# Two mixing layers on one core: the gate function on ScalarE, the centred input moved, and the ternary weights made during the convolution

## The chip, the core and the metric

The kernel runs on one core of a Trainium2 chip. Its time is that of one execution on the device in microseconds. The median of three runs is the number that is compared, and the profiled execution is one more run with a time of its own.

## The reference

Four parts follow each other on an input of 16 batches, 256 channels and 512 positions (float32). Layer 0 mixes `x` with a context by a long causal convolution of products of channels, in 32 heads of 8 channels. Then comes a feed-forward block whose weights are ternary and whose activations are rounded to 8 bits:

```python
def _weight_quant(w):
    s = jnp.clip(jnp.mean(jnp.abs(w)), 1e-05)
    q = jnp.clip(jnp.round(w / s), -1.0, 1.0) * s
...
h = _rmsnorm(x, norm_w)
gv = _bitlinear(h, w_gv)
value, gate = jnp.split(gv, 2, axis=-1)
h = value * jax.nn.silu(gate)
h = _bitlinear(h, w_out)
return residual + h
```

Layer 1 is an attention of 16 heads and a routed block of 64 experts with 6 chosen for each row. Neither of the two is touched by the change.

## The kernel before, in words

The 4096 rows are 32 tiles of 128 rows by 512, kept in SBUF as `X` from the end of the first mixing on. The program is a row of stages. Each stage has one instruction stream for each engine, semaphores between them, and ends in a barrier of all engines. No stage overlaps the next.

1. `transpose_in` loads `x` and the context and turns them, so that positions lie on partitions.
2. `ssm_attention` runs over 32 heads. SP loads a strip of the filter for the head (line 281), ACT copies the windows `kw` and `qw` of the head (290, 291), POOL forms products `kv` (306), PE multiplies by the filter (363, 40 matmuls a head, sums in four PSUM banks), DVE multiplies by `qw` and sums (388, 389, 395), and POOL adds what wraps round (317 to 327). `kw` and `qw` have two slots, and ACT waits for a free slot of `qw` until DVE is through with the head two before.
3. `transpose_out` runs over 16 batches: ACT copies a batch out of `qT` (445), PE turns it (457, 8 transposes), DVE adds `x` (473), which SP loads into two slots (437).
4. `ternary_weight` runs twice, as stage `w1` for 8 chunks of 1 MB and as `w2` for 4. SP loads all chunks (580), ACT sums their magnitudes (589), PE and DVE form the scale (607, 628 to 630), and for each chunk DVE scales and rounds (634, by adding 1.5 * 2^23) and clips (635), ACT takes the constant off again and writes bf16 (596), PE turns it (615, 16 transposes), and DVE and ACT copy it to its place (574). Beside `w1`, DVE forms the statistics of the 32 tiles (502 to 510) and at its end the reciprocal deviations (99 to 103, 520 to 534, with the roots on ACT, 539).
5. `bit_ffn` runs over the 32 tiles in a loop of two tiles a turn. PE forms gate and value in four quarters of 512 columns, two PSUM banks each (`up`, 874, 8 matmuls a quarter). ACT takes the tanh of half the gate (822), DVE adds 1 and multiplies by the gate (`gate`, 714), multiplies by the value (`product`, 718) and takes the largest magnitude (`maximum`, 723). The bank pair is free after `product`. After the last quarter DVE forms the scale of the tile (732 to 736) and the front of the tile two ahead: centred and weighted input `u` (696), its largest value (697) and five or six small steps (698 to 703). POOL rounds the hidden values in two passes (792, 797) and then the input of the tile two ahead (781, 785). PE turns the hidden values of the tile before between the second and third quarter (`h_in`, 885), the next input after the fourth (`x_in`, 864), and then multiplies by the second weight matrix for the tile before (`down`, 895, 16 matmuls). ACT copies both from PSUM (833, 827) and scales the residual (838), and DVE adds the output (741).
6. The attention and the routed block follow.

Within one engine the order is as written, so an instruction behind a waiting one waits too. The order of PE in the loop of stage 5 is:

```python
up(n, s, 0)
up(n, s, 1)
h_in(n - 1, 1 - s)
up(n, s, 2)
up(n, s, 3)
x_in(n + 1, 1 - s)
down(n - 1, 1 - s, 0)
down(n - 1, 1 - s, 1)
```

## Time and profile before

| what | value |
|---|---|
| median of 3 runs | 3094.76 us (3092.22 to 3096.63) |
| profiled execution, its own time | 3088.55 us |
| its span in the trace | 3086.9 us |
| busy: PE, DVE, ACT, POOL | 2405.8, 1921.4, 1158.5, 1241.1 us |
| mean granted clock of TensorE, share of full speed | 0.911 |

PE, DVE, ACT, POOL and SP are the five engines (TensorE, VectorE, ScalarE, GpSimd and SyncE), and PEld is the weight load of TensorE. A busy share is the mean over stages that differ, so a stage is read on its own, by its stretch of the time axis (microseconds from the start of the span). In a timeline row several instructions of one kind may be merged; the bracket gives the idle time of the engine ahead of the row and what ended it, as the trace infers it.

### The profile page before, as it was taken

How to read it: one execution, taken by the hardware profiler on the slowest of the kernel's cores; microseconds unless marked ns; L12 is line 12 of the kernel's file. 1: busy time of each engine (PE TensorE's matmuls, PEld its weight loads, DVE VectorE, ACT ScalarE, POOL GpSimd, SP SyncE). 2: the span in 40 equal slices, each digit the busy share in tenths (PEclk: the TensorE clock that was granted, in tenths of full speed). 3: DMA queues.
4: the chain of work that ended last, by engine and by line, in shares of the span. 5: the costliest groups of instructions: out<-in, count | busy, mean ns of one | idle time of the engine just before them, and what ended most of it. 6: DMA issues, size and time to landing. Idle time of an engine off the chain costs nothing. (4 is left out here: it accounts for less than half of the span.)

```text
span 3086.9 us, 39445 instructions
## 1 busy us (share of the span) xinstructions
PE 2405.8 (78%) x10762; PEld 1137.9 (37%) x10796; DVE 1921.4 (62%) x3784; ACT 1158.5 (38%) x1598; POOL 1241.1 (40%) x1609
## 2 busy tenths in 40 slices
PE   5999983378788846998999999998985667289982
PEld 4666652233333321222222222222221445155551
DVE  7888886578888865666666666666661344144441
ACT  5111113533333311555555555555554211023320
POOL 3667650034433313233333333333312567555552
PEclk8999995599999967999999999999997777699996
DMA  6000006298000005455555555655521453399997
GB/s 227 21 23 21 24 27 204 101 302 255 0 0 0 0 21 104 85 103 106 109 114 100 101 110 106 108 108 98 97 54 58 178 228 117 107 269 284 279 262 156
DMA packets 247181, 359.83 MB, mean 117 GB/s; under 512 B 35828, under 2 KB 143860, under 8 KB 245536
## 3 DMA queue, kind: packets, MB, share of 16 engines
q1 hardware_dynamic: 196832, 250.82, 33.4%
q0 software_dynamic: 50240, 107.80, 14.0%
q8 instruction: 40, 0.66, 0.1%
q14 instruction: 69, 0.57, 0.1%
HBM read 195.83 MB, written 195.81 MB: 127 GB/s over the span
## 5 line engine op out<-in xcount | busy, mean ns | idle before, releaser
L1205 DVE TENSOR_REDUCE att_mx<-att_pm 128x1 f32<-128x512 f32 x1024 | 641.3, 685 | 405.1 <-PE att_pm L1401 400.3
L1320 ACT ACTIVATE att_pT<-att_pex 128x1024 f32<-128x1024 f32 x512 | 525.3, 1029 | 461.2 <-PE att_pex L1435 461.1
L1401 PE MATMUL att_pm<-att_ks,att_qs 96*128 96x512 bf16 x1024 | 403.1, 395 | 77.7 <-DVE att_mx L1205 39.6
L1435 PE MATMUL att_pex<-att_qs,att_ks 99*128 99x512 bf16 x1024 | 384.7, 383 | 5.7 <-DMA att_qs<-att_mrow 4.0
L363 PE MATMUL ssm_y<-ssm_kv,ssm_strip 128*128 128x320 f32 x1280 | 354.2, 436 | 30.2 <-POOL ssm_kv L306 29.7
L363 PEld LDWEIGHTS ssm_y<-ssm_kv,ssm_strip 128*128 128x128 f32 x1280 | 241.8, 191 | 142.4 <-POOL ssm_kv L306 45.3
L1234 POOL TENSOR_TENSOR att_pad<-att_zero 128x1 f32<-128x1 f32 x112 | 21.4, 191 | 670.8 <-ACT att_on L1293 552.5
L1418 PE MATMUL att_pav<-att_pT,att_va 128*32 128x512 f32 x2048 | 270.3, 605 | 15.6 <-ACT att_on L1293 13.8
L1401 PEld LDWEIGHTS att_pm<-att_ks,att_qs 96*128 96x128 bf16 x1024 | 99.4, 97 | 487.9 <-DVE att_mx L1205 414.9
L1531 POOL DMA_INDIRECT slot_rows<-route_xr,route_target x192 | 186.6, 972 | 95.3 <-issue 57.1
L822 ACT ACTIVATE ffn_th<-ffn_pg,ffn_chalf 128x512 f32<-128x512 f32 x128 | 88.0, 688 | 283.1 <-PE ffn_pv L874 215.8
L874 PE MATMUL ffn_pg<-w1T,ffn_xqT 128*128 128x512 bf16 x497 | 130.4, 384 | 62.3 <-DVE ffn_hm L718 42.5
L306 POOL TENSOR_TENSOR ssm_kv<-ssm_kw 128x640 f32<-128x640 f32 x128 | 160.2, 1252 | 14.0 <-ACT ssm_kw L291 11.9
L775 POOL TENSOR_TENSOR ffn_pad<-ffn_zero 128x1 f32<-128x1 f32 x128 | 33.5, 262 | 301.1 <-DVE ffn_sc L735 287.2
L395 DVE TENSOR_REDUCE qT<-ssm_terms 128x1024 f32 (+1 forms) x128 | 152.0, 1188 | 0.0
L1820 PE MATMUL moe_pd<-moe_wd,moe_h 64*128 64x512 f32 x256 | 126.8, 615 | 25.8 <-DVE moe_h L1787 25.7
L388 DVE TENSOR_TENSOR ssm_terms<-ssm_y,ssm_qw 128x640 f32<-128x640 f32 x128 | 107.5, 840 | 48.1 <-PE ssm_y L363 40.8
L1812 PE MATMUL moe_pu<-moe_xT,moe_wu 128*128 128x256 f32 x512 | 132.0, 402 | 6.6 <-DMA moe_wd<-in_L_ffn_w_down 5.7
L1744 POOL DMA_INDIRECT out<-moe_y,moe_iy x64 | 98.9, 1545 | 90.8 <-DVE moe_y L1793 27.9
L1278 POOL TENSOR_TENSOR att_prt<-att_qf,att_prt 128x512 bf16<-128x512 f32 x64 | 74.1, 1158 | 151.3 <-ACT att_prt L1313 151.1
L290 ACT COPY ssm_qw<-qT 128x512 f32 x32 | 19.8, 618 | 302.8 <-DVEq L408 302.8
L1435 PEld LDWEIGHTS att_pex<-att_qs,att_ks 99*128 99x128 bf16 x1024 | 98.4, 98 | 94.3 <-issue 35.6
(255 smaller groups left out, 4035.7 us busy)
## 6 DMA issues: line engine op xcount, KB each, us to landing
slot_rows<-ffn_blank SPq DMA_DIRECT2D x8, 4616.0 KB, 45.2
moe_xg<-slot_rows SPq DMA_DIRECT2D x64, 577.0 KB, 11.4
qk_parts<-att_prt SPq DMA_DIRECT2D x64, 384.0 KB, 2.5
att_qs<-qk_parts SPq DMA_DIRECT2D x192, 128.0 KB, 4.4
att_ks<-qk_parts SPq DMA_DIRECT2D x192, 128.0 KB, 7.7
weighted<-att_on POOLq DMA_DIRECT2D x64, 256.0 KB, 4.7
moe_wu<-in_L_ffn_w_up SPq DMA_DIRECT2D x64, 256.0 KB, 8.9
tin_xin<-in_x SPq DMA_DIRECT2D x16, 512.0 KB, 5.6
```

The source lines that it names most:

```text
L306: nc.gpsimd.tensor_tensor(o, a, b, ALU.mult).then_inc(kv_done, 1)
L363: i = nc.tensor.matmul(py[lt][:, half * NBH:(half + 1) * NBH, 0:ND * HD0], strip[:, s, (lt - mt) * P:(lt - mt + 1) * P], kv[:, s, mt, half ...
L395: nc.vector.tensor_reduce(qT[:, lt, :, bass.ds(HD0 * h, HD0)], tm[:, :, 0:HD0, :], AX.X, ALU.add).then_inc(out_done, 1)
L874: i = nc.tensor.matmul(ps[j % 2][:, :], xqT[:, s, k, :], w1T[:, k, col:col + L], start=(k == 0), stop=(k == LT - 1))
L1205: nc.vector.tensor_reduce(mx[:, c:c + 1], pm[c % 2][:, :], AX.X, ALU.max).then_inc(S["mx_out"], 1)
L1320: nc.scalar.activation(pT[:, u % 2, h, :, :], pex[h % 2][:, :, :], ACT.Exp, scale=SCALE).then_inc(S["ex_out"], 1)
L1401: nc.tensor.matmul(pm[c % 2][:, :], qs[0:KS, s, j, q * P:(q + 1) * P], ks[0:KS, s, j, :], start=True, stop=True).then_inc(S["mx_mm"], 1)
L1418: mm = nc.tensor.matmul(pav[32 * i:32 * i + 32, :], va[:, s, 2 * half + k, (GH * g + i) * VW:(GH * g + i) * VW + 32], pT[:, half, i, k, :] ...
L1435: mm = nc.tensor.matmul(pex[h % 2][:, k, :], ks[0:KS + PARTS, s, GH * (u // 2) + h, key * P:(key + 1) * P], qs[0:KS + PARTS, s, GH * (u // ...
L1531: nc.gpsimd.indirect_dma_start(out=rows[:, :], out_offset=bass.IndirectOffsetOnAxis(ap=target[:, g % XR, i, k:k + 1], axis=0), in_=xr[:, g ...
L1812: mm = nc.tensor.matmul(pu[e % 2][:, :], wu[:, e % XB, k, :], xT[:, e % 2, k, :], start=(k == 0), stop=(k == LT - 1))
L1820: mm = nc.tensor.matmul(pd[ST * (e % 2) + j][:, :], h[:, e % 2, j * P:(j + 1) * P], wd[:, e % XB, :], start=True, stop=True)
```

## The change

The two weight stages go. Their loads, sums of magnitudes and rounding move into `ssm_attention`. While heads 0 to 11 run, ACT sums the magnitudes of one chunk a head; after head 13 DVE forms the two scales; while heads 16 to 27 run, ACT multiplies and rounds a chunk (Identity with scale and bias) and takes the sign after the constant is off again (Sign), and SP writes the chunk to DRAM as bf16. All of these loads and stores are issued by SP between the strips, and its loop and that of ACT are written out. In `transpose_out` PE takes `qT` directly, and turns one weight chunk behind each of the batches 2 to 13; the chunks come back from DRAM through two slots on the queue of SP, ACT copies them to their place, and DVE forms the statistics of a batch after it has added the next. `x` has four slots in place of two. A common buffer (`arena`, cut by `Cut`) holds the tiles of the first two stages and then the two weight matrices.

In `bit_ffn` ACT takes Silu with the whole scale, `gate` goes, `product` multiplies it by the value, and two of the small steps of the front go. `centred` (line 696 before) moves behind the third `product` and `largest` (697) behind the fourth.

```diff
+W1C, W2C = F1 // P // 4, F2 // L
+WC = W1C + W2C
+def ssm_attention(nc, kpad, qT, cT, arena, gv, wo, tern, sums_out, scales):
...
+    TOTAL_H, TERN_H = 14, 16
...
+            def weight_in(c, used, value):
+                if value > 0:
+                    sp.wait_ge(used, value)
...
+            for h in range(H0):
+                strip_in(h)
+                if h < WC:
+                    weight_in(h, sum_done, h - 1)
...
+                if TERN_H - 2 <= h < TERN_H - 2 + WC:
+                    c = h - TERN_H + 2
+                    weight_in(c, tern_done, c - 1)
+                if TERN_H < h <= TERN_H + WC:
+                    c = h - TERN_H - 1
+                    sp.wait_ge(tern_done, c + 1)
+                    sp.dma_start(tern[c], wq[:, c % 2, :, :].rearrange("p i d -> p (i d)")).then_inc(tern_out[c % 2], 16)
...
+            def magnitudes(c):
+                act.wait_ge(w_loaded[c % 2], 16 * (c // 2 + 1))
+                nc.scalar.activation(wq[:, c % 2, :, :], wf[:, c % 2, :, :], ACT.Abs, accum_out=sums[:, c:c + 1]).then_inc(sum_done, 1)
+            def ternary(c):
+                act.wait_ge(w_loaded[c % 2], 16 * (WC // 2 + c // 2 + 1))
+                if c == 0:
+                    act.wait_ge(rs_done, 1)
+                    act.wait_ge(biased, 2)
+                if c >= 2:
+                    act.wait_ge(tern_out[c % 2], 16 * (c // 2))
+                w = wf[:, c % 2, :, :]
+                k = int(c >= W1C)
+                nc.scalar.activation(w, w, ACT.Identity, scale=rs[:, k:k + 1], bias=up[:, 0:1]).then_inc(rounded, 1)
+                act.wait_ge(rounded, c + 1)
+                nc.scalar.activation(wq[:, c % 2, :, :], w, ACT.Sign, bias=down[:, 0:1]).then_inc(tern_done, 1)
+            for h in range(H0):
+                windows(h)
+                if h < WC:
+                    magnitudes(h)
+                if TERN_H <= h < TERN_H + WC:
+                    ternary(h - TERN_H)
...
+            def scale():
+                dve.wait_ge(wide_in, 16)
+                ch = Chain(dve, total)
+                nc.vector.tensor_reduce(tot[:, 0:1], wide[:, 0:W1C * P], AX.X, ALU.add)
+                ch.step(nc.vector.tensor_reduce(tot[:, 1:2], wide[:, W1C * P:WC * P], AX.X, ALU.add))
...
+            with dve.Fori(1, TOTAL_H // 2) as g:
+                body(2 * g, 0)
+                body(2 * g + 1, 1)
+            scale()
+            with dve.Fori(TOTAL_H // 2, H0 // 2) as g:
...
+def transpose_out(nc, x, qT, X, ident, identb, tern, w1T, w2T, norm):
...
+            def x_in(n):
+                if n >= XS:
+                    sp.wait_ge(x_done, CT * (n - XS + 1))
+                sp.dma_start(xin[:, n % XS, :, :], x[n].rearrange("(t p) l -> p t l", p=P)).then_inc(xl[n % XS], 16)
+            def w_in(c):
+                if c >= 2:
+                    sp.wait_ge(w_done, 2 * (c - 1))
+                sp.dma_start(wq[:, c % 2, :, :], tern[c].rearrange("p (i d) -> p i d", d=L)).then_inc(wl[c % 2], 16)
+            for n in range(B):
+                x_in(n)
+                if n < 2:
+                    w_in(n)
+                if 0 <= n - FIRST - 1 and n - FIRST + 1 < WC:
+                    w_in(n - FIRST + 1)
...
+            def batch(n):
+                for t in range(CT):
+                    if n >= 2:
+                        pe.wait_ge(x_done, CT * (n - 2) + t + 1)
+                    for lt in range(LT):
+                        i = nc.tensor.transpose(pt[CT * (n % 2) + t][:, lt * P:(lt + 1) * P], qT[:, lt, n, t * P:(t + 1) * P], ident[:, :])
+                    i.then_inc(t_done, 1)
+            def weight(c):
+                pe.wait_ge(wl[c % 2], 16 * (c // 2 + 1))
+                for half in range(2):
+                    if c >= 2:
+                        pe.wait_ge(w_out, 2 * (c - 2) + half + 1)
+                    for j in range(2):
+                        for k in range(4):
+                            i = nc.tensor.transpose(pw[2 * (c % 2) + half][:, j, k, :], wq[:, c % 2, 2 * half + j, k * P:(k + 1) * P], identb[:, :])
+                    i.then_inc(w_done, 1)
+            for n in range(B):
+                batch(n)
+                if 0 <= n - FIRST < WC:
+                    weight(n - FIRST)
...
+            for n in range(B + 1):
+                if n < B:
+                    dve.wait_ge(xl[n % XS], 16 * (n // XS + 1))
                     for t in range(CT):
                         dve.wait_ge(t_done, CT * n + t + 1)
...
+                        nc.vector.tensor_tensor(at(X, CT * n + t), pt[CT * (n % 2) + t][:, :], xin[:, n % XS, t, :], ALU.add).then_inc(x_done, 1)
+                if n > 0:
+                    dve.wait_ge(x_done, CT * n)
+                    norm.tile_stats(dve, CT * (n - 1), n - 1, group=CT)
+            norm.finish_vector(dve)
...
+            def centred(n, s):
+                dve.wait_ge(S["u_free"], n + 1)
+                nc.vector.scalar_tensor_tensor(u[:, s, :], at(X, n), mean[:, bass.ds(n, 1)], g[:, :], ALU.subtract, ALU.mult).then_inc(S["front"], 1)
+            def largest(n, s):
+                dve.wait_ge(S["front"], 5 * n + 1)
+                nc.vector.tensor_reduce(am[:, :], u[:, s, :], AX.X, ALU.max, apply_absolute_value=True).then_inc(S["front"], 1)
...
-                cf.step(nc.vector.tensor_scalar(chalf[:, s:s + 1], cc[:, s:s + 1], 0.5, None, ALU.mult))
-                cf.step(nc.vector.tensor_tensor(kappa[:, s:s + 1], chalf[:, s:s + 1], cc[:, s:s + 1], ALU.mult))
-            def gate(n, s, j):
+            def product(n, s, j):
...
-                nc.vector.scalar_tensor_tensor(sg[:, j % 2, :], th[:, j % 2, :], 1.0, pg[j % 2][:, :], ALU.add, ALU.mult).then_inc(S["th_free"], 1)
-            def product(n, s, j):
-                dve.wait_ge(S["th_free"], 2 + 4 * n + j + 1)
-                nc.vector.tensor_tensor(hm[:, s, j, :], sg[:, j % 2, :], pv[j % 2][:, :], ALU.mult).then_inc(S["vg_free"], 1)
+                nc.vector.tensor_tensor(hm[:, s, j, :], th[:, j % 2, :], pv[j % 2][:, :], ALU.mult).then_inc(S["vg_free"], 1)
...
             def body(n, s):
-                gate(n, s, 0)
+                ahead = type(n) is not int or n < NT - 2
+                product(n, s, 0)
                 if type(n) is not int or n >= 2:
                     back(n - 2, s)
-                product(n, s, 0)
-                gate(n, s, 1)
                 maximum(n, s, 0)
                 product(n, s, 1)
-                gate(n, s, 2)
                 maximum(n, s, 1)
                 product(n, s, 2)
-                gate(n, s, 3)
+                if ahead:
+                    centred(n + 2, s)
                 maximum(n, s, 2)
                 product(n, s, 3)
+                if ahead:
+                    largest(n + 2, s)
                 maximum(n, s, 3)
                 scales(n, s)
-                if type(n) is not int or n < NT - 2:
+                if ahead:
                     front(n + 2, s)
...
-            def tanh(n, s, j):
+            def silu(n, s, j):
                 act.wait_ge(S["vg_done"], 4 * n + j + 1)
-                act.wait_ge(S["th_free"], 4 * n + j + 1)
-                act.wait_ge(S["front"], 7 * n + 6)
-                nc.scalar.activation(th[:, j % 2, :], pg[j % 2][:, :], ACT.Tanh, scale=chalf[:, s:s + 1]).then_inc(S["th_done"], 1)
+                act.wait_ge(S["vg_free"], 4 * n + j + 1)
+                act.wait_ge(S["front"], 5 * n + 5)
+                nc.scalar.activation(th[:, j % 2, :], pg[j % 2][:, :], ACT.Silu, scale=cc[:, s:s + 1]).then_inc(S["th_done"], 1)
```

## Rows read from the trace of the kernel before

**Rows 1.** Windows by stage: stretch, length, busy by engine, PEclk, DMA share, GB/s

```profile
70.00:457.00 387.00, 354.23 (x1280) 241.79 (x1280) 337.46 (x385) 56.05 (x128) 264.29 (x512) 0.99 0.08 22
...
457.00:505.00 48.00, 30.70 (x128) 24.33 (x128) 20.62 (x32) 16.64 (x16) 0.22 (x1) 0.54 0.57 175
```

**Rows 2.** Timeline, one convolution head: start us, length us, what, idle before

```profile
253.25 11.01 PE L363 MATMUL ssm_y<-ssm_kv,ssm_strip 128*128 128x320 f32 x40 [0.54 <-POOL ssm_kv L306]
...
264.30 0.84 DVE L388 TENSOR_TENSOR ssm_terms<-ssm_y,ssm_qw 128x640 f32<-128x640 f32 x1 [0.86 <-PE ssm_y L363]
...
266.14 0.62 ACT L290 COPY ssm_qw<-qT 128x512 f32 x1 [9.79 <-DVEq L408]
```

**Rows 3.** Groups by line, weight stages: count, busy us, mean ns, idle before

```profile
L589 ACT ACTIVATE w_wq<-w_wf 128x2048 bf16<-128x2048 f32 x12 | 22.9, 1910 | 28.8 <-DMA w_wf<-in_L_ffn_w_gv 20.1 <-DMA w_wf<-in_L_ffn_w_out 8.7
...
L634 DVE TENSOR_SCALAR w_t<-w_wf,w_rs 128x2048 f32<-128x2048 f32 x12 | 15.4, 1279 | 0.1
```

**Rows 4.** Timeline, transposes back and the two weight stages

```profile
459.48 1.96 PE L457 MATMUL tout_pt<-ident,tout_qs 128*128 128x128 f32 x8 [6.45 <-ACT tout_qs L445]
...
462.15 1.29 DVE L473 TENSOR_TENSOR X<-tout_pt,tout_xin 128x512 f32 x2 [5.35 <-DMA tout_xin<-in_x]
...
505.82 2.47 DVE L502 BATCH_NORM_STATS2 w_stats<-X 128x6 f32 x4
...
508.86 0.17 DVE L510 COPY w_mv<-w_mv 128x8 f32 x1
...
547.78 1.89 PE L615 MATMUL w_pt<-identb,w_wq 128*128 128x128 bf16 x16 [1.94 <-ACT w_wq L596]
...
565.21 0.17 DVE L520 COPY mean<-w_mv 128x32 f32<-128x32 f32 x1
...
571.87 1.92 SPq L580 DMA_DIRECT2D w_wf<-in_L_ffn_w_out  x4
...
576.62 1.91 ACT L589 ACTIVATE w_wq<-w_wf 128x2048 bf16<-128x2048 f32 x1 [7.29 <-DMA w_wf<-in_L_ffn_w_out]
...
605.09 0.33 SPq L679 DMA_DIRECT2D ffn_g<-in_L_ffn_norm_w  x1
```

**Rows 5.** Groups by line on PE in the feed-forward stage, 605 to 1113 us

```profile
L874 PE MATMUL ffn_pg<-w1T,ffn_xqT 128*128 128x512 bf16 x497 | 130.4, 384 | 62.3 <-DVE ffn_hm L718 42.5 <-PE ffn_po L895 17.5 <-ACT ffn_xqT L827 1.8
...
L885 PE MATMUL ffn_ph<-identb,ffn_hq 128*128 128x128 bf16 x512 | 34.9, 222 | 15.7 <-POOL ffn_hq L797 15.7
```

**Rows 6.** Timeline on PE, one feed-forward tile and one late hand-over

```profile
873.07 1.03 PE L874 MATMUL ffn_pg<-w1T,ffn_xqT 128*128 128x512 bf16 x4 [0.40 <-PE ffn_po L895]
...
877.10 1.06 PE L885 MATMUL ffn_ph<-identb,ffn_hq 128*128 128x128 bf16 x16 [0.41 <-POOL ffn_hq L797]
...
879.52 0.81 PE L874 MATMUL ffn_pg<-w1T,ffn_xqT 128*128 128x512 bf16 x3 [1.36 <-DVE ffn_hm L718]
...
888.47 1.03 PE L874 MATMUL ffn_pg<-w1T,ffn_xqT 128*128 128x512 bf16 x4 [0.80 <-PE ffn_po L895]
...
1091.09 1.02 PE L874 MATMUL ffn_pg<-w1T,ffn_xqT 128*128 128x512 bf16 x4 [0.30 <-PE ffn_ph L885]
```

**Rows 7.** Groups by line on DVE and ACT in the feed-forward stage

```profile
L714 DVE SCALAR_TENSOR_TENSOR ffn_sg<-ffn_th,ffn_pg 128x512 f32<-128x512 f32 x128 | 87.7, 685 | 57.7 <-PE ffn_pv L874 44.4 <-ACT ffn_th L822 8.7 <-DVE ffn_kappa L703 3.6
...
L697 DVE TENSOR_REDUCE ffn_am<-ffn_u 128x1 f32<-128x512 f32 x32 | 22.0, 686 | 1.1
...
L822 ACT ACTIVATE ffn_th<-ffn_pg,ffn_chalf 128x512 f32<-128x512 f32 x128 | 88.0, 688 | 283.1 <-PE ffn_pv L874 215.8 <-DVE ffn_u L696 61.1 <-DVE ffn_chalf L702 6.1
...
L822 ACT ACT_TABLE_LOAD x1 | 1.3, 1283 | 0.0
```

**Rows 8.** View of the tile ffn_u: ns min/median/max, first and last start

```profile
L696 DVE SCALAR_TENSOR_TENSOR ffn_u<-X,mean,ffn_g x32: 751/2348/2353, 608.6 to 1070.5; 128x512 f32<-128x512 f32 x32
```

**Rows 9.** Timeline, from the scale of a tile (DVE) to its rounded values (POOL)

```profile
872.07 0.21 DVE L735 TENSOR_SCALAR ffn_sc<-ffn_r,ffn_kappa 128x1 f32<-128x1 f32 x1
...
875.07 1.89 POOL L797 TENSOR_SCALAR ffn_hq<-ffn_t 128x2048 bf16<-128x2048 f32 x1
```

More of the change, by code:

```diff
@@ L117, with __init__, __call__, transpose_in @@
 ROWS = HD0 + WRAPPED
[L120 removed]
+ARENA = 12288
+class Cut:
+    def __init__(self, buf):
+        self.buf, self.at = buf, 0
+    def __call__(self, *shape):
+        n = math.prod(shape)
+        v, self.at = self.buf[:, self.at:self.at + n], self.at + n
+        names = "abcd"[:len(shape)]
+        return v.rearrange(f"p ({' '.join(names)}) -> p {' '.join(names)}", **dict(zip(names, shape)))
+def transpose_in(nc, x, ctx, ssm, D, kpad, ident, qT, cT, arena):
     XS, CS, NS, RS = 6, 4, 4, 2
@@ L266, in ssm_attention @@
         spill_step, spilled, added = st.sem("spill_step"), st.sem("spilled"), st.sem("added")
+        w_loaded, tern_out = st.sems("w_loaded", 2), st.sems("tern_out", 2)
+        sum_done, sum_out, wide_in, total, rs_done, rounded, tern_done, biased = (
+            st.sem(n) for n in ("sum_done", "sum_out", "wide_in", "total", "rs_done", "rounded", "tern_done", "biased"))
         block = st.block()
@@ L274, in _, with strip_in @@
         def _(sp):
-            with sp.Fori(0, H0 // 2) as g:
-                for s in range(2):
-                    src = kpad[bass.ds(2 * g + s, 1), 1:1 + L]
-                    src = bass.AP(tensor=src.tensor, offset=src.offset, ap=[[1, P], [1, L]])
-                    sp.wait_ge(strip_free, 2 * g + s + 1)
-                    sp.dma_start(strip[:, s, :], src).then_inc(sl[s], 16)
+            def strip_in(h):
+                sp.wait_ge(strip_free, h + 1)
+                src = kpad[h:h + 1, 1:1 + L]
+                src = bass.AP(tensor=src.tensor, offset=src.offset, ap=[[1, P], [1, L]])
+                sp.dma_start(strip[:, h % 2, :], src).then_inc(sl[h % 2], 16)
@@ L283, in _, with windows @@
+            for slot in range(2):
+                sp.wait_ge(tern_out[slot], 16 * WC // 2)
         @block.scalar
         def _(act):
-            with act.Fori(0, H0 // 2) as g:
-                for s in range(2):
-                    h = 2 * g + s
-                    for src, dst, free, done in ((cT, kw, kw_free, kw_done), (qT, qw, qw_free, qw_done)):
-                        act.wait_ge(free, h + 1)
-                        nc.scalar.copy(dst[:, s, :, 0:HD0], head(src, h)).then_inc(done, 1)
-                        nc.scalar.copy(dst[:, s, :, HD0:WRAP], head(src, h)[:, :, 0:WRAP - HD0]).then_inc(done, 1)
+            def windows(h):
+                for src, dst, free, done in ((cT, kw, kw_free, kw_done), (qT, qw, qw_free, qw_done)):
+                    act.wait_ge(free, h + 1)
+                    nc.scalar.copy(dst[:, h % 2, :, 0:HD0], head(src, h)).then_inc(done, 1)
+                    nc.scalar.copy(dst[:, h % 2, :, HD0:WRAP], head(src, h)[:, :, 0:WRAP - HD0]).then_inc(done, 1)
```

254 lines of the change are left out of this document (87 added, 167 removed).

## The prediction

> **What bounds the kernel now.** The sum is made against the profiled execution, 3088.55 us; it lies 6.2 us under the median of the runs shown, 3094.76, so the change in time is worked out on the one and taken off the other. About 6 us (0.2%) is what a measurement of this kernel can tell from no change.
>
> Since no stage overlaps the next, I read the windows by stage first and then, in each stage that the change touches, the timeline and the groups of waits. The page's chain shows only the experts at the end, which the change leaves alone.
>
> The convolution, 387 us, is bound by PE: 354 us busy at a granted clock of 0.99 [rows 1], and PE stands still only some 0.5 us between heads [rows 2]. ACT is busy 56 us of the 387 [rows 1] and idle 9.79 us of each head, until DVE frees a window slot [rows 2]. DVE has to wait for PE too, 0.86 us there [rows 2].
>
> From the first add of the transposes back (462.15) to the first load of the feed-forward (605.09) lie 143 us [rows 4]. The transposes ran at a granted clock of 0.54 and moved 175 GB/s, with PE busy 31 us of 48 [rows 1]: no engine is full, DVE waits for `x` [rows 4].
>
> In the feed-forward I read PE tile by tile. One tile took 15.40 us, from 873.07 to 888.47, and in it PE waited 0.41 us for rounded values from POOL and 1.36 us for a product of DVE [rows 6]. Over the stage these two waits are 15.7 and 42.5 us [rows 5]. The first product is late because DVE is still at the front of the tile two ahead, where the centred input takes 2348 ns in most tiles and 751 ns at best [rows 8].
>
> **The change, part by part.**
>
> *Weights beside the convolution.* ACT gets one pass of 1.91 us a head in 12 heads [rows 3], and in 12 others two passes; Identity with two pointers and Sign are not in the trace, I take 2 us each, near that row. Below 1.9 us a pass nothing speaks for; a pass of double length would be 3.8. That is 2 to 4 us against 9.79 us of idleness a head [rows 2], so it costs nothing. The cover would be gone if a pass waited for its load: SP issues the load behind the strip of its head, and behind a 1 MB load ACT started 4.75 us after its issue (571.87 to 576.62) [rows 4]; 4.75 + 2.1 is still under 9.79. The windows of the next head are queued behind it on ACT, and POOL waits for those. The rounding loads come two heads ahead. SP itself is late for a strip only if it waits over a head for ACT. The scales add two reductions and a few small steps to DVE, once. From 0.69 us for 512 values [rows 7] I work out about 2.8 us; DVE makes it good from its waits of 0.86 us a head, since PE needs its banks a whole head later. I take +1, between 0 and +2.8. No row makes a gain likely here, as PE's work stays.
>
> The Trainium skill, page "ScalarE: Activation LUTs", section "Rules for kernel authors", would have plain multiplies and adds on VectorE and not on ScalarE. The trace agrees as to length, 1279 ns for the scale-and-round pass on DVE and 1910 ns for a pass of as many values on ACT [rows 3]; if the passes lay on the path, the sum would lose 12 x 0.63 = 7.6 us by the rule, and it loses nothing by the idle row.
>
> *Transposes back, with weights and statistics.* PE needs 1.96 us a batch and 1.89 us a chunk [rows 4], 3.85 us where both come. DVE needs 1.29 us for the two adds and about 2.0 for the statistics of two tiles (half of 2.47, and the 0.74 us of small steps up to 509.03) [rows 4], 3.3 us together. ACT has four copies a chunk and is the least busy. The loads bind the batches another way: SP issues a chunk when PE is through with the one two before, and the next `x` is queued behind that wait. With two slots, a landing of 6.0 us with its issue (above the 4.75 of the load shown, since `x` shares the queue) and 1.89 us on PE, a chunk takes (6.0 + 1.9)/2 = 3.95 us. So 12 batches at 3.95 and 4 at 3.3 make 60.6 us from the first add, 462.15 to 522.8. The last steps of the statistics and the stage change took 6.66 us (565.21 to 571.87) [rows 4], which gives 529.4 for the next stage's first load instead of 605.09: -75 us. Bounds: with DVE alone as the limit (16 x 3.3) it is -83; if 14.7 MB (8.4 of `x`, 6.3 of weights) move at the 175 GB/s of this stage [rows 1], 84 us from 457, it is about -56.
>
> *Feed-forward.* DVE loses 128 gates of 685 ns and two small steps a tile, and the centred input comes at a time when POOL has long done with the hidden values, so 751 ns instead of 2348 [rows 7, 8]. That is over 4 us of 15.4, and DVE is then far from the bound. PE is: 15.40 less 0.41 and less what of 1.36 exceeds the 0.30 that PE needs for its own hand-over anyway [rows 6] leaves 13.9 us a tile. So the gain is not DVE's but the waits of PE: 42.5 - 31 x 0.30 = 33.2 us, and of the 15.7 us about 5 (0.41 in every other tile is 6; the first and last tile keep theirs) [rows 5, 6]. I take -38 us. Silu is not in the trace; I take tanh's 688 ns [rows 7], the same shape from PSUM; double that would still leave ACT under 10 us a tile.
>
> What is late next is the hidden path: from the last quarter's matmuls over ACT, DVE and POOL to the next `h_in`. It came 0.41 us late in the tile shown. The change takes one gate off it (0.69), puts the largest value of the next tile in front of the last maximum (+0.69) and the centred input behind the third product, where DVE would have waited for the fourth quarter anyway. Rounding follows in 4.68 us (872.28 to 876.96) [rows 9], part of it contention with the centred input, which is now gone. PE's request comes no earlier counted from the last quarter, since nothing between them shrinks. I make it 0.3 to 0.6 us in time.
>
> *Sum:* +1 - 75 - 38 = -112 us, 2976.6 for the profiled execution and **2983** for the median. All other stages keep their time.
>
> **Rivals.**
>
> A. *The hidden path takes the place of the wait removed.* If `largest` and `centred` lie on it in full (0.69 + 0.75) or the centred input still meets POOL (2.35), `h_in` comes about 0.8 us late in 31 tiles: +25, 3008. For it: the path is already late by 0.41 [rows 6]. Against: the gate that goes is as long as what comes.
>
> B. *Transfers bind the transposes back.* At 175 GB/s the gain there is 56 in place of 75: 3002. For it: `x` and chunks share one queue, and a late chunk holds the next `x`. Against: those 175 GB/s were two slots waiting, not a full queue [rows 1, 4].
>
> C. *Silu and the copies need different tables.* The stage has one table load of 1283 ns [rows 7]. Four switches a tile would be 5.1 us on ACT, and the second pair of quarters comes some 1.9 us later by my estimate (two loads less the 0.7 us that ACT waits there now); most hides under PE's 13.9, about 0.7 us a tile does not: +22, 3005. Against: tanh ran between copies and Identity with one load. The Trainium skill, page "ScalarE: Activation LUTs", section "Table sets: the hidden batching unit", says that cheap functions such as copy and identity stand in every set; no run here shows it for Silu.
>
> D. *Slower than before: windows come late in the convolution, and PE loses its clock.* If a load or a DRAM store holds ACT over 9.8 us a head, POOL's products and PE wait. PE stood at 0.99 with gaps of 0.5 us, and at 0.54 where it was idle a third of the time [rows 1, 2]. At the lower level, 1.2 GHz, a head's 11.0 us double; 11 of the 24 heads with weights would eat the 112 us, and all 24 give 3247. Against: the 9.79 us of room and a landing of 4.75 [rows 2, 4]. The Trainium skill, page "TensorE: Matmul & The Clock Gate", Part 1, has it that throttling is the default and activity releases it; the trace agrees in these two stages.
>
> **How the numbers follow.** The forecast gets 0.66, A 0.15, B 0.10, C 0.05, D 0.04. Low end: -83 and -49 (all 58 us of waits less 9 of hand-overs), 2963. High end: A together with a part of B, 3012; this leaves out D and the sums of A and B in full, with the corners of the bounds. All cases but D are faster by far over 6 us. So faster 0.95, same 0.02, slower 0.03 (D at fewer heads could end near zero).
>
> **What would show it.** The convolution should keep about 387 us with ACT's idle time cut to 5 to 8 us a head and PE's clock at 0.99. From the first add to the first load of the feed-forward should be 67 us, with DVE and PE both over 80% busy. A feed-forward tile should take 13.9 us, with a wait of 0.3 before the third quarter, the centred input near 751 ns, and the wait for rounded values near zero. A wait of 0.5 us or more for rounded values in each tile would show A; DVE or PE waiting for loads in the transposes, B; more than two table loads, C. The forecast is wrong if the convolution grows by over 5 us, or if DVE still holds PE in the feed-forward.

## The result, and the profile after

The changed kernel takes 2971.19 us (median of 4 runs, 2966.75 to 2976.65), against 3095.05 us for the kernel before beside it. The ratio is 0.9602, 95% interval 0.9584 to 0.9619. The profiled execution took 2966.75 us, span 2965.1 us, at a mean granted clock of 0.923 (0.911 before).

The windows by stage, of the convolution, the transposes back with the weights, and the feed-forward (stretch, its length, busy time and count of PE, PEld, DVE, ACT and POOL, granted clock, DMA share, GB/s):

```profile
68.00:456.00 388.00, 353.85 (x1280) 241.54 (x1280) 340.35 (x393) 127.90 (x176) 264.53 (x512) 0.99 0.35 105
456.00:516.50 60.50, 34.37 (x320) 29.21 (x320) 50.28 (x163) 25.00 (x50) 0.00 (x0) 0.78 0.67 244
516.50:985.00 468.50, 398.23 (x2190) 186.11 (x2191) 280.13 (x659) 190.24 (x258) 187.66 (x259) 0.97 0.33 102
```

In the convolution PE's busy time is that of [rows 1] and its clock is still 0.99, while ACT's busy time went from 56 to 127.9 us. The two weight stages are gone. The transposes that took them in run at 0.78 and 244 GB/s instead of 0.54 and 175.

Stage by stage, read as from one first instruction to the next, the two profiled executions differ by -121.8 us of span: start -0.9, convolution -0.1, transposes and weights -87.4 (142.9 to 55.5), feed-forward -46.7 (508.2 to 461.5), attention **+13.0** (1237.1 to 1250.1), routing +4.5, experts -4.2, the rest 0. The attention's code wasn't touched.

*Convolution.* The timeline of two heads that round a chunk on ACT:

```profile
251.90 11.01 PE L445 MATMUL ssm_y<-arena 128*128 128x320 f32 x40 [0.54 <-POOL arena L388]
...
263.93 11.00 PE L445 MATMUL ssm_y<-arena 128*128 128x320 f32 x40 [1.02 <-issue]
265.21 0.62 ACT L348 COPY arena<-qT 128x512 f32<-128x512 f32 x1 [5.06 <-DVEq L490]
...
266.04 2.10 ACT L364 ACTIVATE ssm_wf<-ssm_wf,ssm_up,ssm_rs 128x2048 f32<-128x2048 f32 x1
268.17 2.00 ACT L366 ACTIVATE ssm_wqf<-ssm_wf,ssm_down 128x2048 bf16<-128x2048 f32 x1
```

The two passes take 2.10 and 2.00 us, and ACT still waits 5.06 us for DVE to free its slot, where it waited 9.79 [rows 2]. PE's 11.0 us a head are unchanged.

*Transposes.* The timeline of DVE, from one batch to the next:

```profile
487.99 1.29 DVE L602 TENSOR_TENSOR X<-tout_pt,tout_xin 128x512 f32<-128x512 f32 x2
489.21 0.69 DVE L631 BATCH_NORM_STATS2 tout_stats<-X 128x6 f32<-128x512 f32 x1
...
490.81 0.17 DVE L639 COPY tout_mv<-tout_mv 128x4 f32<-128x4 f32 x1
491.01 1.29 DVE L602 TENSOR_TENSOR X<-tout_pt,tout_xin 128x512 f32<-128x512 f32 x2
```

No row has an idle time ahead of it. A batch takes 491.01 - 487.99 = 3.02 us, which is DVE's own work, and 16 of them are 48.3 us of the 55.5. The group of the adds, from 461 to 511 us, says the same for the whole stretch:

```profile
L602 DVE TENSOR_TENSOR X<-tout_pt,tout_xin 128x512 f32<-128x512 f32 x32 | 20.6, 686 | 7.6 <-DMA tout_xin<-in_x 7.2
```

5.8 of the 7.2 us of waiting for `x` is the one wait ahead of the first add.

*Feed-forward.* The timeline of PE over one tile, with POOL's last pass over the hidden values, and PE's groups over the stage:

```profile
733.26 1.04 PE L909 MATMUL ffn_pg<-arena,ffn_xqT 128*128 128x512 bf16 x4 [0.40 <-PE ffn_po L930]
...
734.34 1.90 POOL L832 TENSOR_SCALAR ffn_hq<-ffn_t 128x2048 bf16<-128x2048 f32 x1
...
736.72 1.06 PE L920 MATMUL ffn_ph<-identb,ffn_hq 128*128 128x128 bf16 x16
738.06 1.03 PE L909 MATMUL ffn_pg<-arena,ffn_xqT 128*128 128x512 bf16 x4 [0.28 <-PE ffn_ph L920]
...
741.99 0.38 PE L899 MATMUL ffn_px<-identb,ffn_xq 128*128 128x128 bf16 x4 [0.30 <-PE ffn_pv L909]
742.76 3.61 PE L930 MATMUL ffn_po<-arena,ffn_hqT 128*128 128x512 bf16 x16 [0.39 <-PE ffn_px L899]
747.13 1.03 PE L909 MATMUL ffn_pg<-arena,ffn_xqT 128*128 128x512 bf16 x4 [0.76 <-PE ffn_po L930]
```

```profile
L909 PE MATMUL ffn_pg<-arena,ffn_xqT 128*128 128x512 bf16 x512 | 134.1, 385 | 27.1 <-PE ffn_po L930 16.8 <-PE ffn_ph L920 9.0 <-ACT ffn_xqT L862 1.4
...
L920 PE MATMUL ffn_ph<-identb,ffn_hq 128*128 128x128 bf16 x512 | 34.9, 223 | 6.8 <-POOL ffn_hq L832 6.8
```

The tile takes 13.87 us (747.13 - 733.26) instead of 15.40 [rows 6]. Both are the longer of two kinds that take turns: the tile behind each takes 13.53 us now (747.13 to 760.66) and took 15.06 (888.47 to 903.53), so either kind lost 1.5 us. The 42.5 us that PE waited for DVE [rows 5] are gone, with 9.0 us of PE's own hand-over in their place; the wait for rounded hidden values fell from 15.7 to 6.8 us, two waits at the start and the end. All waits that are left in a tile are of PE for PE. The groups of ACT and DVE have the two new forms:

```profile
L857 ACT ACTIVATE ffn_th<-ffn_pg,ffn_cc 128x512 f32<-128x512 f32 x128 | 88.0, 687 | 246.2 <-PE ffn_pv L909 246.2
...
L857 ACT ACT_TABLE_LOAD x1 | 1.3, 1283 | 0.0
...
L730 DVE SCALAR_TENSOR_TENSOR ffn_u<-X,mean,ffn_g 128x512 f32<-128x512 f32 x32 | 23.9, 746 | 4.8 <-DMA ffn_g<-in_L_ffn_norm_w 4.7
```

Silu takes 687 ns and needs one table load, with copies between its passes. The centred input takes 746 ns on average, where it took 2348 in most tiles [rows 8].

### The profile page after: what moved, and what is told of

The parts are those of the page before. It is cut to its first block and busy times, and to the rows that moved or that the text cites. A ratio compares the mean times of both kernels' runs of the same rounds, so it can differ in the third digit from the quotient of the medians.

```text
span 2965.1 us, 38525 instructions
## 1 busy us (share of the span) xinstructions
PE 2395.6 (81%) x10792; PEld 1129.7 (38%) x10792; DVE 1750.9 (59%) x3568; ACT 1176.3 (40%) x1618; POOL 1231.7 (42%) x1609
## 5 line engine op out<-in xcount | busy, mean ns | idle before, releaser
L1422 PE MATMUL att_pm<-att_ks,att_qs 96*128 96x512 bf16 x1024 | 406.3, 398 | 80.6 <-DVE att_mx L1226 41.8
L445 PE MATMUL ssm_y<-arena 128*128 128x320 f32 x1280 | 353.8, 436 | 31.2 <-POOL arena L388 28.6
L445 PEld LDWEIGHTS ssm_y<-arena 128*128 128x128 f32 x1280 | 241.5, 191 | 143.2 <-POOL arena L388 42.2
L1439 PE MATMUL att_pav<-att_pT,att_va 128*32 128x512 f32 x2048 | 272.4, 608 | 15.7 <-ACT att_on L1314 13.9
L857 ACT ACTIVATE ffn_th<-ffn_pg,ffn_cc 128x512 f32<-128x512 f32 x128 | 88.0, 687 | 246.2 <-PE ffn_pv L909 246.2
L751 DVE TENSOR_TENSOR ffn_hm<-ffn_th,ffn_pv 128x512 f32<-128x512 f32 x128 | 87.3, 682 | 156.0 <-ACT ffn_th L857 156.0
L388 POOL TENSOR_TENSOR arena<-arena 128x640 f32<-128x640 f32 x128 | 160.2, 1252 | 16.6 <-ACT arena L349 14.8
L909 PE MATMUL ffn_pg<-arena,ffn_xqT 128*128 128x512 bf16 x512 | 134.1, 385 | 27.1 <-PE ffn_po L930 16.8
L477 DVE TENSOR_REDUCE qT<-arena 128x1024 f32 (+1 forms) x128 | 152.2, 1190 | 0.0
L470 DVE TENSOR_TENSOR arena<-ssm_y,arena 128x640 f32<-128x640 f32 x128 | 107.5, 840 | 45.6 <-PE ssm_y L445 38.0
L810 POOL TENSOR_TENSOR ffn_pad<-ffn_zero 128x1 f32<-128x1 f32 x128 | 24.7, 193 | 263.7 <-DVE ffn_sc L768 250.5
L909 PE MATMUL ffn_pv<-arena,ffn_xqT 128*128 128x512 bf16 x512 | 132.7, 382 | 0.0
```

Source lines behind the costliest of these rows:

```text
L388: nc.gpsimd.tensor_tensor(o, a, b, ALU.mult).then_inc(kv_done, 1)
L445: i = nc.tensor.matmul(py[lt][:, half * NBH:(half + 1) * NBH, 0:ND * HD0], strip[:, s, (lt - mt) * P:(lt - mt + 1) * P], kv[:, s, mt, half ...
L470: nc.vector.tensor_tensor(straight, y, shifted, ALU.mult)
L477: nc.vector.tensor_reduce(qT[:, lt, :, bass.ds(HD0 * h, HD0)], tm[:, :, 0:HD0, :], AX.X, ALU.add).then_inc(out_done, 1)
L909: i = nc.tensor.matmul(ps[j % 2][:, :], xqT[:, s, k, :], w1T[:, k, col:col + L], start=(k == 0), stop=(k == LT - 1))
L1422: nc.tensor.matmul(pm[c % 2][:, :], qs[0:KS, s, j, q * P:(q + 1) * P], ks[0:KS, s, j, :], start=True, stop=True).then_inc(S["mx_mm"], 1)
```

## The experiments

The table has all profiled executions, in us. "Falls" are stretches of the attention in which TensorE's granted clock goes to half and comes back, counted in windows of 2 us, without the first and last 130 us of the stage. "DVE" is by how many instructions VectorE's program is longer than that of the kernel before, counted in the traces with each loop once and without branches and instructions that only wait for or set a semaphore. A time from one run is marked 1.

| kernel | convolution | transposes, weights | feed-forward | attention | falls | DVE | kernel's time |
|---|---|---|---|---|---|---|---|
| before | 387.8 | 142.9 | 508.2 | 1237.1 | 0 | 0 | 3095.05 |
| after | 387.7 | 55.5 | 461.5 | 1250.1 | 5 | +60 | 2971.19 |
| before_again | 388.0 | 142.8 | 510.3 | 1244.4 | 2 | 0 | 3092.07 (1) |
| after_again | 387.6 | 55.5 | 461.3 | 1250.8 | 8 | +60 | 2968.44 (1) |
| ffn_only | 388.2 | 143.0 | 462.4 | 1254.7 | 7 | -40 | 3060.23 |
| weights_only | 386.9 | 55.9 | 512.0 | 1240.2 | 1 | +100 | 3005.49 |
| centred_back | 387.8 | 55.5 | 461.4 | 1247.9 | 5 | +60 | 2970.49 |
| gate_kept | 387.3 | 55.5 | 505.2 | 1241.6 | 2 | +100 | 3001.87 |
| tout_no_stats | 387.5 | 46.7 | 462.4 | 1238.6 | 2 | -51 | 2950.57 (1) |
| tout_two_x | 387.9 | 56.6 | 460.7 | 1244.4 | 5 | +60 | 2964.47 (1) |
| forty_more | 389.2 | 55.6 | 462.4 | 1239.9 | 1 | +100 | 2955.47 |
| late_ffn | 387.8 | 55.5 | 432.7 | 1251.1 | 8 | +60 | 2937.14 (1) |
| late_both_forty | 361.1 | 55.5 | 432.8 | 1241.2 | 0 | +100 | 2902.33 |
| five_passes | 390.2 | 55.5 | 460.4 | 1247.6 | 5 | +60 | 2968.54 (1) |

**The halves, and both kernels again.** ffn_only is the kernel before with the new feed-forward alone, weights_only the changed kernel with the old one (the edit turned round). The core of the edit:

```diff
-                nc.vector.scalar_tensor_tensor(sg[:, j % 2, :], th[:, j % 2, :], 1.0, pg[j % 2][:, :], ALU.add, ALU.mult).then_inc(S["th_free"], 1)
...
+                nc.scalar.activation(th[:, j % 2, :], pg[j % 2][:, :], ACT.Silu, scale=cc[:, s:s + 1]).then_inc(S["th_done"], 1)
```

> The kernel before with the new feed-forward stage alone. If the gain there is what PE no longer waits (42.5 and 15.7 us of waits give way to hand-overs of 0.3 us a tile), the stage loses about 45 us and the whole is near 3050. If part of the gain needs the weight stages gone (clock or loads at the start of the stage), it is less: 3060 or more. If the extra 13 us in the attention of the changed kernel come with this half, its attention takes 1250 us in place of 1237 and the whole is near 3063.

> The changed kernel with the old feed-forward stage: the weights alone. If the halves do not touch each other, the way from the first add of the transposes back to the feed-forward is 55.5 us again in place of 143, and the whole is near 3006. If the extra 13 us in the attention come with this half, near 3019.

> The changed kernel once more, unaltered. If the 13 us in the attention are scatter from run to run, its attention takes something between 1235 and 1255 us and another value than 1250. If they belong to the change, 1250 again within 3.

> The kernel before once more, unaltered. Scatter: its attention takes another value than 1237, up to 1250. A property of the kernel: 1237 again within 3.

ffn_only has the ratio 0.9892 (0.9871 to 0.9912), weights_only 0.9729 (0.9702 to 0.9756): 33 and 84 us, together nearly the 123 us of the whole, so the halves don't depend on each other. The longer attention comes with the feed-forward half, 1254.7 against 1240.2 us. The repeats speak in part against scatter and in part for it: after_again comes out at 1250.8, but before_again takes 1244.4, 7.3 us more than the kernel before in its first profile, and has two falls where that had none. So single profiles of the attention scatter by some 7 us, and their difference of 13 needs other evidence, below.

**Which part of the feed-forward change gave the gain.** centred_back puts the centred input and its largest value back to the end of the body, ahead of the front. gate_kept leaves them in mid-body and forms the gate as before (the diff above turned round). The edit of centred_back:

```diff
                 product(n, s, 2)
-                if ahead:
-                    centred(n + 2, s)
                 maximum(n, s, 2)
                 product(n, s, 3)
-                if ahead:
-                    largest(n + 2, s)
...
+                    centred(n + 2, s)
+                    largest(n + 2, s)
```

> The kernel after, with the centred input and the largest value of the tile two ahead put back behind the third product, that is to the end of VectorE's body, ahead of the front, where the kernel before had them. TensorE-bound theory: VectorE has some 7 us of room in a tile of 13.9 us, and the next tile's first product needs the centred input only two tiles later, so the place costs nothing by itself: feed-forward 461 to 464 us, whole kernel 2968 to 2975, even if the centred input takes 2.35 us again instead of 0.75. Rival (the place is what matters): the centred input meets GpSimd at the tile's end, the first product of the next tile comes late again by some 0.8 us in 31 tiles, feed-forward 480 to 490 and the kernel 2990 to 3000. For the attention stage, which ran 12 us longer with the new feed-forward: 1250 to 1255 if it goes with the SiLU form, 1237 to 1245 if it goes with the order of VectorE's program.

> The kernel after, but with the gate function formed as before (tanh on ScalarE, one extra pass on VectorE before each product); the centred input stays in mid-body. If the gain is the gate's 0.69 us a quarter alone: VectorE gets 2.7 us more a tile and is late with the first product again, tile 14.5 to 15.4 us, feed-forward 480 to 508 and the kernel 2990 to 3018. If the place of the centred input alone gave the gain (751 instead of 2348 ns, 1.6 us of VectorE's time a tile): tile near 13.9, feed-forward 462 to 468, kernel 2970 to 2976. I expect about half, 485 and 2993. Attention: 1250 to 1255 if its extra time goes with the place of the centred input, 1237 to 1245 if it goes with SiLU.

centred_back: 461.4 us, ratio 0.9595 (0.9568 to 0.9623), no change from the kernel after. Its groups (DVE's centred input, PE's matmuls of the gate) show why:

```profile
L730 DVE SCALAR_TENSOR_TENSOR ffn_u<-X,mean,ffn_g 128x512 f32<-128x512 f32 x32 | 69.0, 2156 | 12.4 <-DVE ffn_c L769 7.9 <-DMA ffn_g<-in_L_ffn_norm_w 4.4
...
L907 PE MATMUL ffn_pg<-arena,ffn_xqT 128*128 128x512 bf16 x497 | 130.8, 385 | 30.6 <-PE ffn_po L928 16.9 <-PE ffn_ph L918 12.0 <-ACT ffn_xqT L860 1.8
```

The centred input takes 2156 ns again, 45 us more of DVE's time over the stage, and PE waits for nobody but itself. gate_kept gives 505.2 us, 7 less than weights_only and far more than the 485 expected. Its timeline around one late hand-over, and PE's group:

```profile
740.42 1.97 POOL L839 TENSOR_SCALAR ffn_t<-ffn_hm,ffn_sc 128x2048 f32<-128x2048 f32 x1
...
741.52 0.88 DVE L743 TENSOR_TENSOR ffn_kappa<-ffn_chalf,ffn_cc 128x1 f32<-128x1 f32 x1
...
744.68 1.06 PE L932 MATMUL ffn_ph<-identb,ffn_hq 128*128 128x128 bf16 x16 [0.93 <-POOL ffn_hq L844]
```

```profile
L932 PE MATMUL ffn_ph<-identb,ffn_hq 128*128 128x128 bf16 x512 | 35.7, 225 | 41.8 <-POOL ffn_hq L844 41.8
```

The wait for the first product is gone, but another one took its place: PE waits 41.8 us for rounded hidden values (6.8 after), 0.93 and 1.28 us in turn. With a gate still on it, the hidden path has no room for the centred input in mid-body. This is what the prediction's rival A described, and it needs the gate to stay.

The small product `kappa` here takes 0.88 us for one value a partition, up to 742.40, just when POOL's pass ends (740.42 + 1.97 = 742.39). Its median here is 882 ns; it was 158 ns in weights_only, where the centred input takes 2350 ns, and the centred input takes 745 ns here. So the stall that had hit the centred input moved to the next instruction of DVE that reads two SBUF tensors. The Trainium skill, page "SBUF — State Buffer", section "SBUF: two separate sides", says that a VectorE operation with two SBUF inputs and a GpSimd operation that reads SBUF exclude each other for a whole instruction; this row agrees, with its 0.88 us.

**What bounds the transposes back.** tout_no_stats leaves out the statistics of the tiles (mean and variance are 1), tout_two_x has two slots for `x` (the last two lines).

```diff
+            nc.vector.memset(norm.mv[:, :, :], 1.0).then_inc(norm.tiles, 1)
...
-                    norm.tile_stats(dve, CT * (n - 1), n - 1, group=CT)
...
-    XS = 4
+    XS = 2
```

> The kernel after, with the statistics of the tiles left out of the transposes back (mean and variance are set to 1 instead). VectorE-bound theory (a batch comes every 3.02 us, adds 1.29 and statistics 1.73): only the adds are left to it, and the stretch from the first add to the feed-forward's first load falls from 55.5 us to what the loads or TensorE allow, 16 batches at 2.2 to 2.6 us and the end, 38 to 46 us. Rival, as the prediction had it (the loads bind with two chunk slots): it stays at 53 to 56 us.

> The kernel after, with two slots for the input x in the transposes back instead of four. If loads are near the bound: a batch must land within two batches of VectorE's time (6.0 us for a landing of about 4.75 to 6 us plus queueing behind the weights), so the stretch of 55.5 us grows to 60 to 75 us. If VectorE is the bound with much room: 55.5 to 57 us.

Without statistics the stretch falls to 46.7 us (a little over what was expected), and now DVE does wait for `x`, as its group of adds shows:

```profile
L603 DVE TENSOR_TENSOR X<-tout_pt,tout_xin 128x512 f32<-128x512 f32 x32 | 20.6, 686 | 24.8 <-DMA tout_xin<-in_x 24.6
```

So the loads would bind at some 41 us for 16 batches (461.7 to 502.8, 2.6 us each), and DVE's 3.02 us lie above that. With two slots it is 56.6 us: slots hardly matter. Both speak against loads as the bound.

**The longer attention.** In each batch of the attention's inner loop PE has one long wait for DVE's maximum. In the profiles with 5 or more falls every second one is 1.84 us (1.75 in ffn_only) instead of 1.49. DVE in two neighbouring batches of the kernel after, first the short, then the long one, and then PE behind the long one:

```profile
1742.96 0.17 DVE L639 COPY att_mv<-att_mv 128x2 f32 x1
1743.25 1.88 DVE L1226 TENSOR_REDUCE att_mx<-att_pm 128x1 f32<-128x512 f32 x3
...
1814.58 0.17 DVE L639 COPY att_mv<-att_mv 128x2 f32 x1
1815.23 1.89 DVE L1226 TENSOR_REDUCE att_mx<-att_pm 128x1 f32<-128x512 f32 x3 [0.47 <-DVE att_mv L639]
```

```profile
1815.98 0.39 PE L1422 MATMUL att_pm<-att_ks,att_qs 96*128 96x512 bf16 x1 [1.84 <-DVE att_mx L1226]
...
1818.47 0.61 PE L1422 MATMUL att_pm<-att_ks,att_qs 96*128 96x512 bf16 x1
1818.87 0.63 PE L1456 MATMUL att_pex<-att_qs,att_ks 99*128 99x512 bf16 x1
```

From the copy to the maximum DVE takes 0.29 us in one batch and 0.65 in the next, though both halves of the loop have the same instructions. PE starts again at 1815.98, and by 1818.47 its matmuls take 0.61 us instead of 0.39. The window of that stretch shows the clock near its lower level, 1.2 GHz, with PE busy all through:

```profile
1817.50:1821.00 3.50, 3.50 (x14) 0.79 (x7) 1.77 (x4) 1.34 (x2) 0.00 (x0) 0.53 0.00 0
```

The five falls of this kernel lose 8.5 us of full clock (each window's length times what its clock lacks, summed). The new feed-forward has 40 instructions less on DVE than the old one (weights_only), so all that follows lies 40 earlier in DVE's program, and tout_no_stats, 111 shorter again, has none of the long waits and only 2 falls although it has the same Silu. forty_more adds forty unused instructions at the start of the convolution stage:

```diff
             nc.vector.memset(down[:, :], -ROUND).then_inc(biased, 1)
+            for i in range(40):
+                nc.vector.memset(filler[:, i:i + 1], 0.0)
```

> The kernel after, with forty single-column memsets of an unused tile added to VectorE's program at the start of the convolution stage, where VectorE waits; nothing else differs. Observation: in the profiles of kernels with the new feed-forward every second batch of the attention stage has a TensorE wait of 1.75 to 1.84 us instead of 1.49, with VectorE standing 0.47 us ahead of a maximum that it waits for on nothing but itself, and 5 to 8 short falls of the clock to half; in kernels with the old feed-forward, and in the one without the tile statistics, all these waits are 1.49 and there are 0 to 2 falls. Theory P (the place of the code in VectorE's program): the attention's code is the same in both, it only lies 40 instructions earlier behind the shorter feed-forward; with forty added it lies where it lay with the old gate, so all the waits are 1.49, 0 to 2 falls, attention 1237 to 1245 instead of 1250, kernel 2957 to 2964. Theory S (it is the SiLU feed-forward itself, its data or its heat): waits of 1.84 again, attention 1247 to 1255, kernel 2968 to 2975.

The timeline of forty_more at the same two batches of the loop (DVE), and the whole attention (its window):

```profile
1884.01 0.17 DVE L642 COPY att_mv<-att_mv 128x2 f32 x1
1884.30 1.89 DVE L1229 TENSOR_REDUCE att_mx<-att_pm 128x1 f32<-128x512 f32 x3
...
1955.61 0.17 DVE L642 COPY att_mv<-att_mv 128x2 f32 x1
1955.90 2.49 DVE L1229 TENSOR_REDUCE att_mx<-att_pm 128x1 f32<-128x512 f32 x4
```

```profile
1017.70:2257.60 1239.90, 1072.14 (x4768) 326.53 (x4768) 751.09 (x1358) 642.45 (x787) 372.61 (x482) 0.96 0.52 97
```

All twelve waits are 1.49 us, one fall is left, and the attention takes 1239.9 us. The kernel takes 2955.47 us, ratio 0.9558 (0.9540 to 0.9577), whose interval lies under that of the kernel after. So the place of the code in DVE's program made the attention longer, not the Silu. What stalls DVE at that place isn't shown, but the traces have a hint. The DMA view of the kernel after, from 1813.5 to 1816.5, has one packet, on a queue of the kind `instruction`:

```profile
q14 instruction: 1, 0.01, 0.6%
```

It starts at 1816.15, 0.92 us behind the start of the late maximum. In all seven profiles with the long waits, each of the 42 late maxima has such an 8 KB packet 0.5 to 1.0 us behind its start; the maxima at the same two places of the loop that aren't late have none within 1.1 us. In forty_more the nearest one is 2.9 us away or more. So the stall lies near a point where instructions are loaded, and the added instructions moved that point. That the loading is the cause isn't shown: the packet starts after the stall, and the view doesn't name the engine that it serves. Nor is it shown why some long waits were followed by a fall and others not: of the five falls in the kernel after, two came right behind a wait of 1.84 us, one behind one of 1.49, and two elsewhere.

**What is left in the feed-forward and the convolution.** late_ffn moves PE's waits for its own finished results, which only release the buffers of POOL and ACT, behind the matmuls that follow. late_both_forty does so in the convolution too, and has the forty instructions.

```diff
-                pe.wait_ge(S["px_done"], n + 1)
-                pe.sem_inc(S["xq_free"], 1)
...
+                if not last:
+                    pe.wait_ge(S["px_done"], n + 2)
+                    pe.sem_inc(S["xq_free"], 1)
...
+                        if lt == 1 and (type(h) is not int or h > 0):
+                            pe.wait_ge(y_done, LT * h)
+                            pe.sem_inc(strip_free, 1)
+                            pe.sem_inc(kv_free, 1)
```

> The kernel after, with TensorE's own waits for its finished results (which only release GpSimd's and ScalarE's buffers) moved behind the matmuls that follow, so that TensorE doesn't drain before it. If the short TensorE waits on TensorE (0.30, 0.39 and 0.76 us in a tile) are such drains, they go: 1 to 1.4 us less a tile, feed-forward 417 to 432 us instead of 461. If another engine is close behind TensorE (the hidden path was only 0.3 to 0.6 us in time by the prediction), TensorE waits for rounded hidden values instead, and the feed-forward takes 445 to 461.

> The kernel after with three things: TensorE's waits moved back in the feed-forward (as in the run before this one), its wait for its own result at the end of each convolution head moved behind the next head's first matmuls, and the forty added instructions of VectorE. Convolution: TensorE stood still some 0.5 us a head, so 387.7 falls to 372 to 380 if VectorE and GpSimd keep up (each is near 10.6 us of work a head), and stays at 385 to 388 if they don't. All together, if each part does what it is meant to: 2895 to 2925 us for the kernel; with the feed-forward and the convolution both held by another engine: 2950 to 2964.

late_ffn takes 28.8 us off the feed-forward, just short of what was expected. PE's groups and timeline:

```profile
L907 PE MATMUL ffn_pg<-arena,ffn_xqT 128*128 128x512 bf16 x497 | 130.1, 383 | 2.9 <-ACT ffn_xqT L862 2.1
...
L915 PE MATMUL ffn_ph<-identb,ffn_hq 128*128 128x128 bf16 x512 | 34.5, 221 | 39.3 <-POOL ffn_hq L832 39.3
```

```profile
751.52 1.06 PE L915 MATMUL ffn_ph<-identb,ffn_hq 128*128 128x128 bf16 x16 [1.08 <-POOL ffn_hq L832]
...
764.25 1.06 PE L915 MATMUL ffn_ph<-identb,ffn_hq 128*128 128x128 bf16 x16 [1.09 <-POOL ffn_hq L832]
```

PE's drains are gone (27.1 us ahead of the gate's matmuls fell to 2.9), the tile takes 12.73 us, and the hidden path is the bound now, 1.08 to 1.09 us late in each tile of the loop. late_both_forty takes 26.6 us off the convolution as well, more than the 8 to 16 expected:

```profile
72.00:436.00 364.00, 351.78 (x1296) 246.53 (x1296) 340.60 (x392) 126.47 (x172) 263.58 (x512) 0.98 0.36 115
```

PE is busy 351.78 of 364 us there. The expectation had counted 0.5 us of idle time a head; every second head has 1.02 to 1.07, as the timeline at the start shows, some 24 us in all. This kernel takes 2902.33 us, ratio 0.9383 (0.9368 to 0.9399), and beats both.

**How much cover ACT has in the convolution.** five_passes does the pass over the magnitudes five times in each of the first twelve heads.

```diff
+                for e in range(4):
+                    nc.scalar.activation(wq[:, c % 2, :, :], wf[:, c % 2, :, :], ACT.Abs).then_inc(extra, 1)
+                    act.wait_ge(extra, 4 * c + e + 1)
```

> The kernel after, with ScalarE's pass over the magnitudes done five times in a row instead of once in the first twelve heads of the convolution (the sums are those of the last pass). Cover theory: ScalarE was idle 9.79 us a head; five passes of 1.91 us and their hand-overs are 9.6 to 10.2 us, so the cover is just used up: the convolution grows by 0 to 12 us (387.7 to 388 to 400) and TensorE's clock stays at 0.99. Rival (no such room, or the clock goes): already the fill of the idle time makes windows late in every head, TensorE loses its clock and the twelve heads take 18 us and more each: the convolution grows by 70 us and more.

The timeline of ACT and PE in one of these heads:

```profile
133.92 7.73 ACT L355 ACTIVATE ssm_wqf<-ssm_wf 128x2048 bf16<-128x2048 f32 x4
137.27 8.04 PE L449 MATMUL ssm_y<-arena 128*128 128x320 f32 x29 [0.54 <-DVEq L493]
...
141.68 1.91 ACT L357 ACTIVATE ssm_wqf<-ssm_wf 128x2048 bf16<-128x2048 f32 x1
143.50 0.18 ACT L357 ACTIVATION_READ_ACCUMULATOR ssm_wqf<-ssm_wf 128x1 f32 x1
143.59 0.60 ACT L349 COPY arena<-X 128x512 f32<-128x512 f32 x1
```

ACT has no idle time left in this head, and the convolution takes 390.2 us, 2.5 more (the kernels with one pass lie between 386.9 and 389.2), with the clock at 0.99. So the cover holds at least five passes, some 9.7 us, about the idle time that the profile of before showed; a sixth wasn't tried.

## Why the prediction was right, and where it missed

The forecast was 2983 us, the kernel takes 2971.19; it lies in the range and on the forecast's side. By its steps:

- **Weights beside the convolution: +1 forecast, -0.1 measured.** The passes took 1.91, 2.10 and 2.00 us (taken: about 2), all hidden, with 5.06 us of idleness left (forecast 5 to 8). PE's "some 0.5 us between heads" was one of two values that take turns, 0.54 and 1.02 to 1.07 us, before as after; the forecast doesn't hang on it. five_passes shows how far the cover goes. Rival D didn't happen. The rule weighed there (the Trainium skill, page "ScalarE: Activation LUTs", section "Rules for kernel authors") would have cost 7.6 us if the passes lay on the path; they didn't.
- **Transposes back: -75 forecast, -87.4 measured, beyond the end of -83.** The step that failed is "The loads bind the batches another way", 3.95 us a batch for 12 batches. DVE binds all 16 at 3.02 us; by the run without statistics the loads alone would allow 2.6 us. Chunks held PE for 7.6 us in the whole stage, and that delay didn't reach DVE. The statistics were also mis-sized, 1.73 us a batch for 2.0, which is why even the bound of "DVE alone" (16 x 3.3) was too long. So "DVE and PE both over 80% busy" holds for DVE (50.28 of 60.5) and not for PE (34.37). Rival B is out: tout_two_x takes slots away and loses 1.1 us.
- **Feed-forward: -38 forecast, -46.7 measured.** The mechanism is as forecast: PE's waits are the gain, the tile shown takes 13.87 us (forecast 13.9), with 0.28 us before the third quarter. The first term came out as taken: 42.5 us of waits for DVE became 8.4 us more of hand-overs, 34.1 us for 33.2. The term that was mis-sized is "of the 15.7 us about 5", which was 8.9: the late hand-overs inside the loop went as forecast (some 6.6 us), but the first and last wait, which were to stay, fell too (from 9.0 to 6.8 us). The two terms make 43.0 of the 46.7 us. The rest, 3.7 us, the sum from groups had no term for; 1.8 of it is busy time of PE (396.8 to 395.1). Whole tiles would have come nearer: 1.5 us in each of 32 is 48 us. One reading was too long: the 1.36 us of [rows 6] stand ahead of three matmuls where the other quarters show four, and the wait holds the missing one, some 0.2 us.
- **"0.3 to 0.6 us in time" for the hidden path** holds for the tile shown: POOL ended at 736.24 (734.34 and 1.90 us) and PE began at 736.72, 0.48 us later; in the other kind of tile it is 0.83 us (749.77 to 750.60). Rival A, in the form of the prediction, didn't happen; gate_kept and late_ffn show how near it was.
- **The place of the centred input gave nothing by itself.** The prediction counted its 1.6 us a tile to DVE's room, not to the gain, and centred_back bears that out: 69.0 us of DVE instead of 23.9 at the same stage length.
- **Rival C is out:** Silu takes 687 ns (taken: tanh's 688) with one table load. The Trainium skill, page "ScalarE: Activation LUTs", section "Step-by-step: what each stage is for", has every function run at the same rate for each element; these two rows agree.
- **"All other stages keep their time" failed.** The attention grew by 13.0 us: six waits longer by 0.35 us (2.1 us) and the 8.5 us of clock lost in five falls make 10.6 of it by estimate, and forty_more gives 10.2 back. The routing's +4.5 us stays open (291.1 us in forty_more, but also 291.8 in late_ffn, without the forty).
- **The range was met in part by luck.** The stages touched gained 134.2 us, 22 more than the sum of the forecast, and the rest lost 12.5 that it had put at nothing. Without that loss the time would have been near 2961 us (3094.76 - 134.2, an estimate), under the low end of 2963, and forty_more, which takes most of it away, measured 2955.47.

## What to carry to other kernels

Read what a moved part costs from the idle time of its new engine in the stage where it goes, and test the cover by filling it: here 9.79 us a head held five passes. Take the gain of an engine's shorter work from the waits of the engine that binds, counted on whole units of the loop, and then ask which path is next: the same hidden path was 0.48 and 0.83 us in time after the change, 0.93 and 1.28 us late with the gate kept and 1.09 us late once PE's drains were gone. When an untouched stage gets longer, run both kernels again to see its scatter, and compare its waits pair by pair.

## What the runs showed of the hardware that was not expected

- VectorE stood 0.26 to 0.36 us longer at one of two equal places of a loop, in every pass, in seven profiles; forty unused instructions ahead of it, or 111 fewer, took that away. Each time an 8 KB instruction packet started 0.5 to 1.0 us behind the late instruction. Together with the falls of the clock that went with it, it was some 10 us of 1250.
- TensorE's clock fell to half for a few microseconds at a time inside a stage where PE is busy 86% (1080 of 1250 us): 5 to 8 times in the programs with the longer wait, 0 to 2 times in those without.
- PE's waits for its own results, with idle times of 0.28 to 1.02 us behind them, were worth 55.4 us in all (28.8 in the feed-forward, 26.6 in the convolution) when they were moved behind later matmuls.
